# Two feed-forwards of a window transformer rewritten, with the rows between two stages fetched earlier and the last norm, sum and store moved inside

## The diff under test

In `relu_pass`, the moments of the coming first norm are taken ahead of the second norm, the bias `b2` is added by GpSimd to a copy `xb` of the normalised rows, the first chunk's gain and offset are applied by VectorE, and ScalarE copies transposed rows before it takes roots. A new `closing_pass` does the second feed-forward, with gains on VectorE, and adds its result to X and takes the norm of the fourth sublayer chunk by chunk. `across_pass` stores fewer rows, loads most result rows back while its last step still computes, and the last four rows of each 32 at its end on two queues. The rotary stage adds each finished tile of its last layer to X and stores it.

```diff
-def add_norm_pass(nc, tag, X, Y, nt, add):
...
-            if add:
-                nc.vector.tensor_tensor(out=X[:, 0:nt, :], in0=X[:, 0:nt, :], in1=Y[:, 0:nt, :], op=ALU.add)
-                dve.drain()
-            for t in range(nt):
-                nc.vector.bn_stats(st[:, t, :], X[:, t, :])
-            dve.drain()
-            for t in range(nt):
-                nc.vector.bn_aggr(mv[:, t, :], st[:, t, :])
-            dve.drain().then_inc(momented, 1)
-            dve.wait_ge(rooted, 1)
-            nc.vector.reciprocal(rs[:, :], sd[:, :])
-            dve.drain()
-            for t in range(nt):
-                nc.vector.tensor_scalar(Y[:, t, :], X[:, t, :], mv[:, t, 0:1], rs[:, t:t + 1], ALU.subtract, ALU.mult)
-
-
-def add_pass(nc, X, Y):
-
-    with nc.Block() as block:
-
-        @block.vector
-        def _(dve):
-            nc.vector.tensor_tensor(out=X[:, 1:NTD, :], in0=X[:, 1:NTD, :], in1=Y[:, 1:NTD, :], op=ALU.add)
-
-
-def store_pass(nc, X, out, stored):
-
-    with nc.Block() as block:
-
-        @block.sync
-        def _(sp):
-            sp.dma_start(out.rearrange("(t p) f -> p t f", p=P), X[:, 1:NTD, :]).then_inc(stored, 16)
-            sp.wait_ge(stored, 16)
...
@@ -293,8 +233,8 @@
                 act.wait_ge(momented, upto(c))
                 nc.scalar.activation(sd[:, 0, :], mv[:, 0, :, 1], ACT.Sqrt, bias=const["eps"][:, 0:1]).then_inc(rooted, 1)
 
-            for c in range(AHEAD):
-                first_root(c)
+            first_root(0)
+            first_root(1)
 
             def step(c, p):
                 if has(c - 1, n_chunks):
@@ -303,60 +243,95 @@
                     for j in range(NJ):
                         act.wait_ge(h_ps, upto(c - 1, NJ, j - NJ + 1))
                         nc.scalar.activation(hT[:, j, :], ph[:, j, 0:ch * P], ACT.Relu, bias=w["b1"][:, j:j + 1]).then_inc(h_sb, 1)
+                if has(c, n_chunks):
+
+                    act.wait_ge(x_ps, upto(c))
+                    act.wait_ge(h_ps, upto(c - 2, NJ))
+                    nc.scalar.copy(x1T[:, p, :], pa[:, 0:ch * P]).then_inc(x_T, 1)
+                if c == 0:
+                    first_root(2)
                 if has(c - 2, n_chunks):
                     act.wait_ge(momented2, upto(c - 2))
                     nc.scalar.activation(sd[:, 1, :], mv[:, 1, :, 1], ACT.Sqrt, bias=const["eps"][:, 0:1]).then_inc(rooted2, 1)
                 if has(c + 1, n_chunks) and c + 1 >= AHEAD:
                     first_root(c + 1)
-                if has(c, n_chunks):
-
-                    act.wait_ge(x_ps, upto(c))
-                    act.wait_ge(h_ps, upto(c - 2, NJ))
-                    nc.scalar.copy(x1T[:, p, :], pa[:, 0:ch * P]).then_inc(x_T, 1)
 
...
         def _(dve):
 
+            def rows(c):
+                return R[:, c * ch:(c + 1) * ch, :]
+
+            def first_moments(c):
+                moments(nc, dve, st[:, 0], mv[:, 0], rows(c), ch).then_inc(momented, 1)
+
             def first_norm(c):
-                x = R[:, c * ch:(c + 1) * ch, :]
-                moments(nc, dve, st[:, 0], mv[:, 0], x, ch).then_inc(momented, 1)
                 dve.wait_ge(rooted, upto(c))
-                dve.wait_ge(gained, upto(c - 1))
-                normalise(nc, dve, xn, x, mv[:, 0], sd[:, 0], rs[:, 0], ch).then_inc(n_sb, 1)
-
-            def second_norm(c):
+                dve.wait_ge(gained, c - 1 if c > 1 else 0)
+                normalise(nc, dve, xn, rows(c), mv[:, 0], sd[:, 0], rs[:, 0], ch).then_inc(n_sb, 1)
+
+            def first_rows():
+                dve.wait_ge(rooted, 1)
+                nc.vector.reciprocal(rs[:, 0, :], sd[:, 0, :])
+                dve.drain()
+                for i in range(ch):
+                    nc.vector.scalar_tensor_tensor(out=xc[:, i, :], in0=R[:, i, :], scalar=mv[:, 0, i, 0:1],
+                                                   in1=w["g1"][:, :], op0=ALU.subtract, op1=ALU.mult)
+                dve.drain()
+                for i in range(ch):
+                    last = nc.vector.scalar_tensor_tensor(out=x1[:, 0, i, :], in0=xc[:, i, :], scalar=rs[:, 0, i:i + 1],
+                                                          in1=w["o1"][:, :], op0=ALU.mult, op1=ALU.add)
+                last.then_inc(x1_first, 1)
+
+            def second_moments(c):
                 dve.wait_ge(y_ps, upto(c))
-                nc.vector.tensor_tensor(out=r2[:, :, :], in0=fm(py[:, 0:ch * P]), in1=x1[:, c % (AHEAD + 1), :, :],
+                dve.wait_ge(xb_sb, upto(c))
+                nc.vector.tensor_tensor(out=r2[:, :, :], in0=fm(py[:, 0:ch * P]), in1=xb[:, c % (AHEAD + 1), :, :],
                                         op=ALU.add).then_inc(y_in, 1)
                 dve.drain()
-                nc.vector.tensor_tensor(out=r2[:, :, :], in0=r2[:, :, :], in1=wide(w["b2"][:, :]), op=ALU.add)
-                dve.drain()
                 moments(nc, dve, st[:, 1], mv[:, 1], r2, ch).then_inc(momented2, 1)
+
+            def second_norm(c):
                 dve.wait_ge(rooted2, upto(c))
                 dve.wait_ge(gained2, upto(c - 1))
                 normalise(nc, dve, yn, r2, mv[:, 1], sd[:, 1], rs[:, 1], ch).then_inc(n2_sb, 1)
                 dve.drain()
 
-            for c in range(AHEAD):
+            first_moments(0)
+            first_rows()
+            for c in range(1, AHEAD):
+                dve.drain()
+                first_moments(c)
                 first_norm(c)
             for c in range(n_chunks):
+                second_moments(c)
+                if c + AHEAD < n_chunks:
+                    first_moments(c + AHEAD)
                 second_norm(c)
                 if c + AHEAD < n_chunks:
                     first_norm(c + AHEAD)
+                    dve.drain()
 
         @block.gpsimd
         def _(pool):
 
             def first_gain(c):
 
-                pool.wait_ge(n_sb, upto(c))
+                x = x1[:, c % (AHEAD + 1), :, :]
+                if c:
+                    pool.wait_ge(n_sb, c)
+                    pool.wait_ge(x_ps, upto(c - AHEAD - 1))
+                    nc.gpsimd.tensor_tensor(out=x, in0=xn[:, :, :], in1=wide(w["g1"][:, :]), op=ALU.mult).then_inc(gained, 1)
+                    pool.drain()
+                    nc.gpsimd.tensor_tensor(out=x, in0=x, in1=wide(w["o1"][:, :]), op=ALU.add).then_inc(x1_sb, 1)
+                    pool.drain()
+                else:
+                    pool.wait_ge(x1_first, 1)
                 pool.wait_ge(y_in, upto(c - AHEAD - 1))
-                x = x1[:, c % (AHEAD + 1), :, :]
-                nc.gpsimd.tensor_tensor(out=x, in0=xn[:, :, :], in1=wide(w["g1"][:, :]), op=ALU.mult).then_inc(gained, 1)
-                pool.drain()
-                nc.gpsimd.tensor_tensor(out=x, in0=x, in1=wide(w["o1"][:, :]), op=ALU.add).then_inc(x1_sb, 1)
+                nc.gpsimd.tensor_tensor(out=xb[:, c % (AHEAD + 1), :, :], in0=x, in1=wide(w["b2"][:, :]),
+                                        op=ALU.add).then_inc(xb_sb, 1)
 
             def second_gain(c):
                 pool.wait_ge(n2_sb, upto(c))
...
+def closing_pass(nc, tag, E, X, w, const, n_chunks, ch):
...
+            def norm_moments(i, c, x):
+                for t in range(ch):
+                    nc.vector.bn_stats(st[:, i, t, :], x[:, t, :])
+                dve.drain()
+                for t in range(ch):
+                    last = nc.vector.bn_aggr(mv[:, i, c, t, :], st[:, i, t, :])
+                last.then_inc(momented[i], 1)
+
+            def inverse(i, c):
+                dve.wait_ge(rooted[i], upto(c))
+                nc.vector.reciprocal(rs[:, i, c, :], sd[:, i, c, :])
+                dve.drain()
+
+            def norm_gain(i, c, mid, src, gain, out, add):
+
+                inverse(i, c)
+                for t in range(ch):
+                    nc.vector.scalar_tensor_tensor(out=mid[:, t, :], in0=src[:, t, :], scalar=mv[:, i, c, t, 0:1],
+                                                   in1=gain, op0=ALU.subtract, op1=ALU.mult)
+                dve.drain()
+                for t in range(ch):
+                    last = nc.vector.scalar_tensor_tensor(out=out[:, t, :], in0=mid[:, t, :], scalar=rs[:, i, c, t:t + 1],
+                                                          in1=add[:, t, :], op0=ALU.mult, op1=ALU.add)
+                return last
+
+            def first(c):
+                x = E[:, chunk(c), :]
+                norm_moments(0, c, x)
+                norm_gain(0, c, xc, x, w["g1"][:, :], x1[:, c, :, :],
+                          w["o1"][:, :].unsqueeze(1).broadcast_to([P, ch, D])).then_inc(x1_sb, 1)
+
+            def second(c):
+                dve.wait_ge(y_ps, upto(c))
+                nc.vector.tensor_tensor(out=r2[:, :, :], in0=py[:, 0:ch * P].rearrange("p (a n) -> p a n", n=P),
+                                        in1=xb[:, c, :, :], op=ALU.add).then_inc(y_in, 1)
+                dve.drain()
+                norm_moments(1, c, r2)
+                total = X[:, chunk(c), :]
```

(206 more changed lines are left out.)

## What the kernel has to compute

```python

def _ffn(x, w1, b1, w2, b2, g, b):
    h = jax.nn.relu(x @ w1 + b1)                       # 128 -> 512
    return _layernorm(h @ w2 + b2 + x, g, b)           # 512 -> 128

def _L1_attn_ref(enc_input, ...):                      # 64 windows of 32 rows
    x = enc_input.reshape(-1, nl, d)
    x = _mha(x, la_wqs, la_wks, la_wvs, la_pw, la_pb, la_g, la_b)    # within a window
    x = _ffn(x, lf_w1, lf_b1, lf_w2, lf_b2, lf_g, lf_b)              # first feed-forward
    x = x.reshape(b, l // nl, nl, d).transpose(0, 2, 1, 3).reshape(-1, l // nl, d)
    x = _mha(x, sa_wqs, sa_wks, sa_wvs, sa_pw, sa_pb, sa_g, sa_b)    # across windows
    x = _ffn(x, pf_w1, pf_b1, pf_w2, pf_b2, pf_g, pf_b)              # second feed-forward
    return x.reshape(b, nl, l // nl, d).transpose(0, 2, 1, 3).reshape(b, l, d)

x = x + _L1_attn_ref(_layernorm(x, axis=-1), ...)      # third sublayer
x = x + _L1_ffn_ref(_layernorm(x, axis=-1), ...)       # fourth: six layers of rotary attention and gelu feed-forward
```

## The kernel as it stood

| what | value |
|---|---|
| time before, median of 3 (lowest, highest) | 1850.68 us (1847.11, 1971.58) |
| the profiled execution's own time | 1847.38 us |
| span of its slowest core (all cores 1833.2 to 1845.6) | 1845.6 us |
| busy: TensorE, VectorE, ScalarE, GpSimd | 87%, 76%, 77%, 32% |
| first feed-forward, first and last VectorE work | 997.80 to about 1049 us |
| attention across windows, its last sum ends | 1200.39 us |
| second feed-forward and norm, VectorE work | 1208.38 to 1240.05 us |
| rotary layers, first work and last sum | 1240.71 to 1840.10 us |
| one GpSimd gain pass over 128x256 in a feed-forward | 0.72 us |
| VectorE's wait for a root in a feed-forward | 0.36 to 0.77 us |

### Its profile

One profiled execution on the slowest core, in us unless ns is written; L12 is line 12 of the kernel. 1 busy time (PEld: TensorE's weight loads), 2 busy tenths in 40 slices (PEclk: granted clock), 3 DMA queues, 4 the chain that ended last, 5 costly groups with the idle time before them and its releaser, 6 DMA issues. The chain is left out here.

```text
span 1845.6 us, 53767 instructions; the slowest of 8 cores (1833.2 to 1845.6 us)
## 1 busy us (share of the span) xinstructions
PE 1611.9 (87%) x22173; PEld 1007.2 (55%) x22173; DVE 1409.9 (76%) x2270; ACT 1428.0 (77%) x2655; POOL 590.5 (32%) x844
## 2 busy tenths in 40 slices
PE   4699999999999984798896599747999999999996
PEld 2233333333333333576775478634777777777775
DVE  6799999999999965777653545437888887888872
ACT  3499999999999984576664367525998998998985
POOL 1000000000000000222222400027787787877870
PEclk8799999999999996899898899869999999999997
DMA  4400010010000005000002200001010111110000
GB/s 107 147 2 2 2 37 2 2 37 1 2 2 2 2 1 132 20 2 2 3 2 49 69 12 7 6 28 44 19 34 14 39 25 40 25 50 14 2 2 8
DMA packets 62243, 45.95 MB, mean 25 GB/s; under 512 B 27172, under 2 KB 57320, under 8 KB 61232
## 3 DMA queue, kind: packets, MB, share of 16 engines
q1 hardware_dynamic: 60416, 41.73, 8.3%
q10 hardware_dynamic: 1584, 0.79, 0.2%
HBM read 34.31 MB, written 8.19 MB: 23 GB/s over the span
## 5 line engine op out<-in xcount | busy, mean ns | idle before, releaser
L896 DVE TENSOR_REDUCE fa_mxb<-fa_pM 128x2 f32<-128x1024 f32 x512 | 587.7, 1216 | 23.6 <-PE fa_pM L767 23.4
L884 ACT ACTIVATE fa_pexp<-fa_pS 128x512 f32<-128x512 f32 x1024 | 546.4, 596 | 38.2 <-PE fa_pS L809 20.3
L823 PE MATMUL fa_pO<-fa_pexp,A_vst 128*32 128x256 f32 x4096 | 329.9, 391 | 7.0 <-ACT fa_oS L873 5.4
L809 PE MATMUL fa_pS<-A_qst,A_kst 51*128 51x256 bf16 x2048 | 274.8, 274 | 2.6 <-ACT A_qst L861 2.3
L767 PE MATMUL fa_pM<-A_kst,A_qst 51*128 51x512 bf16 x1024 | 251.3, 389 | 21.2 <-DVE fa_mxb L896 7.2
L809 PEld LDWEIGHTS fa_pS<-A_qst,A_kst 51*128 51x128 bf16 x2048 | 94.2, 95 | 227.8 <-ACT fa_pexp L884 186.1
L706 POOL CAST fa_mpart<-fa_mx 128x8 bf16<-128x8 f32 x32 | 6.3, 198 | 573.4 <-DVE fa_mx L900 573.4
L2468 POOL TENSOR_TENSOR D_qc<-D_qc,D_qs 128x256 f32<-128x256 f32 x256 | 178.0, 728 | 3.8 <-DVE D_ss L2368 3.6
L823 PEld LDWEIGHTS fa_pO<-fa_pexp,A_vst 128*32 128x32 f32 x4096 | 83.3, 108 | 133.4 <-issue 77.4
L2094 PE MATMUL D_pj<-D_wqk,D_xs 128*128 128x512 f32 x256 | 139.2, 632 | 6.0 <-DVE D_xs L2355 3.0
L2503 POOL TENSOR_TENSOR D_qn<-D_qc,D_rn 128x512 f32<-128x512 f32 x128 | 129.4, 1043 | 0.2 <-POOL D_qc L2468 0.2
(11 more groups left out here) (298 smaller groups left out, 3226.7 us busy)
## 6 DMA issues: line engine op xcount, KB each, us to landing
D_wqk<-L_ffn_Wqkv SPq DMA_DIRECT2D x6, 1024.0 KB, 6.5
stack_parts<-A_parts SPq DMA_DIRECT2D x24, 192.0 KB, 3.1
D_wv<-L_ffn_Wqkv SPq DMA_DIRECT2D x6, 512.0 KB, 8.0
D_wo<-L_ffn_Wo SPq DMA_DIRECT2D x6, 512.0 KB, 4.2
A_qst<-stack_parts SPq DMA_DIRECT2D x12, 192.0 KB
A_kst<-stack_parts SPq DMA_DIRECT2D x12, 192.0 KB
D_w<-L_ffn_W SPq DMA_DIRECT2D x6, 341.0 KB
stack_parts<-A_parts SPq DMA_DIRECT2D x24, 64.0 KB, 1.8
```

The source lines that it names most:

```text
L809: last = nc.tensor.matmul(score_bank(i)[:, half * QS:(half + 1) * QS], kst[rows, par, j // 2, keys], qst[rows, par, j // 2, q0:q0 + QS], s ...
L823: last = nc.tensor.matmul(pO[32 * j:32 * j + 32, to], vst[:, n // NQ % 2, 2 * kt + half, j, :], pe_[:, kt % 2, j, cols], start=(kt == 0 an ...
L884: nc.scalar.activation(pe_[:, kt % 2, j, :], score_bank(place["scores", n, kt, j]), ACT.Exp, scale=float(HD0) ** -0.5).then_inc(e_sb, 1)
L896: nc.vector.tensor_reduce(mxb[:, n % 2, qt, 2 * jj:2 * jj + 2, kb], pair_bank(i), AX.X, ALU.max).then_inc(max_sb, 1)
```

## A guess before measuring

The prediction took the kernel as bound by its two large attentions, which the change leaves alone. Savings of 5, 2, 3.5 and 2 us summed to 12.5 us, 0.7%, giving 1838 us, range 1829 to 1847.

## On the chip

Run time stayed within half a per cent, down by 0.36%.

The changed kernel takes 1841.83 us (median of 7 runs, lowest 1836.27) beside 1847.93 us for the kernel before: ratio 0.9964, 95% interval 0.9949 to 0.9978, that is about 7 us or 0.4% less. In a second comparison the ratio was 0.9960 (0.9943 to 0.9977). Runs in which one die worked at a lower clock (up to 1974 us, of both kernels) are in the medians and are left out of the ratios.

The account below looks back on a forecast made before the run.

Parts of the forecast that it names:

- First feed-forward: First feed-forward: bias add to GpSimd, moments into waits, chunk from 5.28 to 4.34 us; 5 us less with the opening.
- way to a slower end: Fifth GpSimd pass and VectorE slow each other every chunk, last-layer adds delay every tile: about 1856 us; no separate chance given.
- The opening: Start of the first feed-forward: a gain of about 1 us, counted within that stretch's 5 us.
- Hand-over: Between second attention and second feed-forward, VectorE idle 7.99 us: rows home early, last in small transfers on two queues, 2 us less.
- Second feed-forward: Second feed-forward with norm, 31.7 us: separate norm and a barrier go, VectorE takes about 5 us a chunk; 3.5 us less.
- End: From last residual sum to span's end, 5.5 us: only one tile's add and store remain, 2 us less.

## Afterwards

### Why the prediction was right in direction and range, and twice too large in size

The forecast was 12.5 us less, 1838 us. The kernel became 6.7 to 7.4 us faster (ratios 0.9964 and 0.9960), and 1841.83 us lies in the forecast range. That says little, since the range went up to 1847 us, almost no gain, and the 1838 us were taken off 1850.68 us, where the kernel before then measured 1847.93. The main cause of the measured gain is in three places that turned out as argued or better: the hand-over behind the attention across windows (2.3 us), the second feed-forward with the norm inside (4.8 us), and the end (2.05 us), together about 9.2 us in the mean of the cores. This is read from the stretches of the profiles; no run put one of the three back alone, but hand-over and end kept their length to 0.1 us in the five later profiles of changed kernels. Another 1.6 us came in the attention across windows itself, which the forecast did not have. Two things took the rest away: the first feed-forward gave 1.4 us instead of 5, and the rotary layers cost 5.7 us more.

**First feed-forward, forecast -5 us, measured -1.4.** The step that failed: "Then TensorE and ScalarE set the pace, at 4.34 us as in the second feed-forward". The bias add left VectorE and the moments were taken ahead, as said, but the pace went from 5.28 to 5.54 us in four of the chunks. The forecast had read the diff of ScalarE as harmless. It puts the copy of the transposed rows ahead of the two roots; the copy waits for transposes of rows that GpSimd has only just made, the root waits behind it, VectorE's norm waits 1.37 us for the root, and GpSimd waits for that norm. With nothing changed but the roots back ahead of the copy, the pace was 4.79 us and the stretch 3.4 us shorter, a gain of 4.8 us over the kernel before, where 5 had been forecast. That pace is still not 4.34. The residual add had no wait for TensorE, and GpSimd, whose five passes and gaps took about 4.4 us as forecast (4.3), waited 0.42 us for VectorE in the chunk, so VectorE set it: its two scalings beside GpSimd's new bias add took 1.03 us, against 0.60 us with GpSimd idle, and these 0.43 us are about what is missing. The forecast had named this slowing, but only as a way to a slower end and not in its 4.34 us. The opening gained 1.6 us (12.88 to 11.26 us up to the first residual add, core 1), where 1 had been said.

**Hand-over, forecast -2 us, measured -2.3** (7.9 to 5.6 us between the last sum and the next stage's first moments): the rows were brought home early and the last ones in small transfers, as argued. The stretch with the attention in it gained 3.9 us, 1.6 more, since in the profile after five cores did that attention at a granted clock of 0.96 (137.2 to 137.7 us) and none at 0.92, where before two did it at 0.96 and five at 0.92 (141.4 to 141.6 us). This goes with the kernel: in the two profiles of kernels with the old feed-forwards 11 of 16 cores did the attention at 0.92, in the six with the new ones none of 48. Which part of the change does it was not tried.

**Second feed-forward, forecast -3.5 us, measured -4.8.** The mechanism was right: gains and the last norm on VectorE, which then sets the pace. "About 5 us a chunk" was 4.03 and 4.71.

**End, forecast -2 us, measured -2.05.**

**Rotary layers, not in the sum, measured +5.7 us in the first profile.** The sum took them as unchanged. Their arithmetic was, but 8 TensorE instructions less ahead of them moved the places at which TensorE waits for its next 256 instructions, and pauses over 0.7 us rose from 4.7 to 9.4 us a core. With 8 instructions put back, which only wait for something long done, steps 4 to 25 of the 32 (one tile each) took 385.7 us instead of 387.7 (means of the two pairs of medians), and the kernel 3.0 us less in the median beside the kernel after, by ratios whose intervals overlap. So about 2 to 3 us of the 5.7 are this. When the kernel before got 26 such instructions, the pauses moved too, but its rotary layers did not grow (593.7 us against 594.5): a moved place need not cost time, and why TensorE's next instructions come late at some places stays open. Of the rest, most was on two cores of that one execution (steps 4 to 25 took 395.5 and 402.3 us, against 387.5 in the median), which the repeated profile did not show there. About 1.3 us over the kernel before (385.7 to 384.4) remain with the 8 instructions in place and were not isolated. The strongest way to a slower end that the forecast named, GpSimd and VectorE slowing each other, was seen on VectorE alone: in the first feed-forward its scaling of two tiles took 0.74 us beside GpSimd, 1.03 us where it began together with GpSimd's bias add (in the kernel with the roots first), and 0.60 us alone, while a pass of GpSimd stayed at 0.72 to 0.77 us.

### What to carry to other kernels

Where several engines go round in a loop, read the order of each engine's own queue as part of the loop: an operation that nobody needs soon, put ahead of one that everybody waits for, cost more here (0.75 us a chunk) than the bias add that was taken away (0.67 us). Where engines with long unrolled code are near the bound, a change of a few instructions upstream can move time in a stage that it doesn't touch; before crediting or blaming the change with 0.2%, compare step by step, and move the code by a few idle instructions to see what belongs to its place.

### What the runs showed of the hardware

- In the rotary layers TensorE stopped for 0.7 to 2.5 us, twice for over 3.5, at ends of 256 of its instructions, beside packets of 16 KB on the instruction queue (all of the nearly 300 stops in the steady steps of eight profiles). In steps 4 to 30 six or more cores did so only where the end fell on instructions 435 to 479 of the 546 of a step, in the last fifth of a burst of 128 short loads and matmuls (128 loads in 1.3 us) or just behind it, but for one place at 521. Not every such end cost time: two at 435 and 437 in the kernel before with 26 instructions more had no stop.
- A long stop can cost twice. In the kernel after, core 3 stopped for 3.79 us in step 6:

```profile
1331.32 0.55 PEld L2284 LDWEIGHTS D_pS<-D_kT,D_qT 64*32 64x32 f32 x47 [0.23 <-issue]
1335.66 1.17 PEld L2284 LDWEIGHTS D_pS<-D_kT,D_qT 64*32 64x32 f32 x81 [3.79 <-issue]
```

and the granted clock was at its half, 1.2 GHz, for 6.8 us from 1334.4 us on. The windows view of steps 6 and 7 shows both steps paying for it, at mean clocks of 0.87 and 0.97:

```profile
1318.10:1340.10 22.00, 17.99 (x251) 12.92 (x249) 14.60 (x30) 15.61 (x29) 13.57 (x17) 0.87 0.20 75
1340.10:1358.70 18.60, 18.22 (x289) 14.25 (x287) 14.65 (x28) 16.32 (x31) 13.61 (x17) 0.97 0.01 2
```

- An instruction that only waits for something long done costs TensorE about 0.1 us: 127 of them in a row took 13.7 us, of which 4.5 us lengthened the stage and the rest fell into idle time.
- VectorE's scaling of two tiles of 128x128 took 0.60 us alone and, in the kernel with the roots first, 1.03 us when it began together with an add of 128x256 on GpSimd, which took its usual 0.73 us.
